# New order of loads and products in the first chunks, and a second accumulation bank for layers 1 and 2

### What is the reference?

```python
x = jnp.stack([tbl_f[ids[:, f]] for f in range(32)], axis=1)    # (512, 32, 16)
x0 = h = x
for i in range(3):
    z = (x0[:, :, None, :] * h[:, None, :, :]).reshape(B, F * G, E)
    y = relu(einsum('oc,bce->boe', W[i], z) + b[i][None, :, None])   # 128 outputs
    if i != 2:
        x_keep, h = y[:, :64, :], y[:, 64:, :]
    else:
        x_keep, h = y, y
    xs.append(x_keep)
s = jnp.sum(jnp.concatenate(xs, axis=1), axis=2)                 # (512, 256)
t = relu(concatenate([s, dense_ctx], axis=1) @ W_top1 + b_top1)
t = relu(t @ W_top2 + b_top2)
return t @ W_top3
```

### What does the change do?

The two halves of chunk 0's x_pair are issued by SyncE and ScalarE, one each. SyncE issues chunk 1's store, then its x_rep and x_rot, then its x_pair. In the list of steps, chunk 2's layer 0 comes after the first step of chunk 1's layer 1, no longer after the second. Where ScalarE empties the banks is read from a table, `OUTPUTS`. Layers 1 and 2 take one bank for even chunks and another for odd ones, so a bank is awaited two chunks back. The dense features are transposed before the warming transposes, of which there are 56 instead of 64, and rounded and split before the first products.

```diff
-BUSY = 64
+BUSY = 56
 FIRST = ([(1, 0, k) for k in range(GROUPS)] + [(2, 0, 0), (0, 1, 0)] + [(2, 0, k) for k in range(1, GROUPS)]
-         + [(1, 1, 0), (1, 1, 1), (0, 2, 0), (1, 1, 2), (1, 1, 3)])
+         + [(1, 1, 0), (0, 2, 0)] + [(1, 1, k) for k in range(1, GROUPS)])
...
-RELU2, SUM01, SUM2 = 3, 1, 4
+SUM01, SUM2 = 1, 4
+
+def outputs():
+    at = {(0, c): PLACE[1, c, 0] for c in range(CHUNKS)}
+    at |= {(1, c): PLACE[2, c - 1, GROUPS - 1] if c >= 2 else PLACE[2, c, 0] for c in range(CHUNKS)}
+    at |= {(2, c): PLACE[2, c + 1, 0] if c else PLACE[1, 1, 1] for c in range(CHUNKS - 1)}
+    return at
...
+        banks = [[acc[0], acc[0]], [spare, acc[1]], [x_bank, acc[2]]]
...
+        def load_half(eng, c, k, a):
+            rows = x_dram[c, ROT * a + GROUP * k:ROT * a + GROUP * (k + 1), :]
+            eng.dma_start(x_pair[HALF * a:HALF * (a + 1), c % 2, GROUP * k:GROUP * (k + 1), :],
+                          rows.unsqueeze(0).to_broadcast([HALF, GROUP, N])).then_inc(xp_here[c % 2][k], 16)
...
             store_x(sp, 0)
-            for c in range(2):
-                for k in range(GROUPS):
-                    load_pair(c, k)
+            sp.wait_ge(x_stored[0], 32)
+            for k in range(GROUPS):
+                load_half(sp, 0, k, 0)
+            store_x(sp, 1)
+            sp.wait_ge(start_done, 1)
+            load_x0(sp, 1)
+            for k in range(GROUPS):
+                load_pair(1, k)
...
+            act.wait_ge(dense_turned, 1)
+            nc.scalar.activation(dense_high[:], dense_bank[0:COPIES * EMBED, :], ACT.Copy).then_inc(dense_rounded, 1)
+            act.wait_ge(x_stored[0], 32)
+            for k in range(GROUPS):
+                load_half(act, 0, k, 1)
             act.wait_ge(small_here, 16 * SMALL)
...
             for n, step in enumerate(PLAN):
-                if step.layer and step.k == 0:
-                    layer_out(step.layer - 1, step.chunk)
-                    if step is STEPS[1, 0, 0]:
-                        store_x(act, 1)
-                        load_x0(act, 1)
-                for chunk in range(CHUNKS):
-                    if n == PLACE[2, chunk, GROUPS - 1] + RELU2:
-                        layer_out(2, chunk)
+                for layer, chunk in OUTPUTS:
+                    if OUTPUTS[layer, chunk] == n:
+                        layer_out(layer, chunk)
...
             def open_bank(pair):
-                if pair is OPENS[pair.layer, pair.chunk] and pair.chunk:
-                    pe.wait_ge(kept_out[pair.layer], pair.chunk)
+                used = pair.chunk if pair.layer == 0 else pair.chunk - 1
+                if pair is OPENS[pair.layer, pair.chunk] and used > 0:
+                    pe.wait_ge(kept_out[pair.layer], used)
...
             pe.wait_ge(w_ready, 2)
+            turn_dense()
             for _ in range(BUSY):
```

More of the change, by code:

```diff
@@ L97 @@
 PLACE = {(step.layer, step.chunk, step.k): n for n, step in enumerate(PLAN)}
-RELU2, SUM01, SUM2 = 3, 1, 4
+SUM01, SUM2 = 1, 4
[4 more added lines that the diff above has]
+    return at
+OUTPUTS = outputs()
 def behind():
@@ L244, in wait_made, with bank_of @@
             eng.wait_ge(z_made, step.group)
+        def bank_of(pair):
+            return banks[pair.layer][pair.chunk % 2]
+        def load_half(eng, c, k, a):
+            rows = x_dram[c, ROT * a + GROUP * k:ROT * a + GROUP * (k + 1), :]
+            eng.dma_start(x_pair[HALF * a:HALF * (a + 1), c % 2, GROUP * k:GROUP * (k + 1), :],
+                          rows.unsqueeze(0).to_broadcast([HALF, GROUP, N])).then_inc(xp_here[c % 2][k], 16)
         def store_x(eng, c):
@@ L274, in load_pair @@
                 for a in range(2):
-                    rows = x_dram[c, ROT * a + GROUP * k:ROT * a + GROUP * (k + 1), :]
-                    sp.dma_start(x_pair[HALF * a:HALF * (a + 1), c % 2, GROUP * k:GROUP * (k + 1), :],
-                                 rows.unsqueeze(0).to_broadcast([HALF, GROUP, N])).then_inc(xp_here[c % 2][k], 16)
+                    load_half(sp, c, k, a)
             sp.wait_ge(gather_done[0], 16 * GATHERS)
@@ L396, in sum_components @@
                                         kept.rearrange("p (b e) -> p b e", b=ROWS), AX.X, ALU.add).then_inc(made, 1)
+            dve.wait_ge(dense_rounded, 1)
+            nc.vector.scalar_tensor_tensor(
+                out=dense_parts[:], in0=dense_high[:].bitcast(F32), scalar=signs[0:COPIES * EMBED, 2:3],
+                in1=dense_bank[0:COPIES * EMBED, :], op0=ALU.mult, op1=ALU.add).then_inc(dense_ready, 1)
             dve.wait_ge(first_copied, 1)
@@ L416, in _ @@
                         sum_components(chunk, kept2[:], sum2, kept_out[2], sum2_made)
[L417 to L421, removed]
             def split_top(rounded, count, full, high, low, done):
@@ L468, in squares, with relu @@
                 nc.scalar.activation(zl_high[:], zl_full[:], ACT.Copy).then_inc(last_high, 1)
-            def relu(dst, layer, half=None):
+            def relu(dst, bank, layer, half=None):
                 rows = slice(None) if half is None else slice(HALF * half, HALF * (half + 1))
-                return nc.scalar.activation(dst, acc[layer][rows, :], ACT.Relu, bias=bias[rows, layer:layer + 1])
+                return nc.scalar.activation(dst, bank[rows, :], ACT.Relu, bias=bias[rows, layer:layer + 1])
             def layer_out(layer, chunk):
+                bank = banks[layer][chunk % 2]
                 closes = CLOSES[layer, chunk]
@@ L484, in layer_out @@
                         act.wait_ge(sum2_made, chunk)
-                    relu(kept2[:], 2).then_inc(kept_out[2], 1)
+                    relu(kept2[:], bank, 2).then_inc(kept_out[2], 1)
                     return
@@ L494, in layer_out @@
                 h = h1 if layer == 0 else h2[chunk % 2]
-                relu(h[0:HALF, :], layer, 1)
-                relu(h[HALF:P, :], layer, 1).then_inc(h_ready[layer], 1)
-                relu(kept01[HALF * layer:HALF * (layer + 1), chunk % 2], layer, 0).then_inc(kept_out[layer], 1)
+                relu(h[0:HALF, :], bank, layer, 1)
+                relu(h[HALF:P, :], bank, layer, 1).then_inc(h_ready[layer], 1)
+                relu(kept01[HALF * layer:HALF * (layer + 1), chunk % 2], bank, layer, 0).then_inc(kept_out[layer], 1)
             act.wait_ge(sym_made, 1)
@@ L519, in _ @@
                     high_part(pair)
[L520 to L523, removed]
             act.wait_ge(top_here, 16 * TOPS)
@@ L558, in unsplit @@
                 for i in range(2):
-                    op = nc.tensor.matmul(acc[pair.layer][:], w_direct[:, first + i], products_of(pair)[:, i],
+                    op = nc.tensor.matmul(bank_of(pair)[:], w_direct[:, first + i], products_of(pair)[:, i],
                                           start=i == 0 and pair is OPENS[pair.layer, pair.chunk],
@@ L616, in _ @@
                     split(pair)
-                if step is STEPS[1, 1, 0]:
-                    turn_dense()
             pe.wait_ge(dense_ready, 1)
```

### Where does the old version spend its time?

How to read it: one execution, slowest core, us unless ns; L and a number is a source line. 1 busy time by engine, 2 the same in 40 slices (tenths; PEclk the granted TensorE clock), 3 DMA queues, 4 the chain that set the end, 5 groups by cost and what they waited for, 6 DMA issues and landing times.

```text
span 570.4 us, 3875 instructions
## 1 busy us (share of the span) xinstructions
PE 526.1 (92%) x1362; PEld 255.9 (45%) x1362; DVE 359.9 (63%) x212; ACT 135.6 (24%) x193; POOL 191.6 (34%) x162
## 2 busy tenths in 40 slices
PE   2986079699999999999999999999999999999998
PEld 2632034345454544445454545454544445454445
DVE  1243157393949586776949393939495876857642
ACT  1111014312314041414131222213040414130313
POOL 5770072635160707061524334251703030300000
PEclk9988769989999999999999999999999999999999
DMA  6799898279697969697969797796968595540100
GB/s 220 144 187 212 194 263 177 57 201 200 154 230 155 224 146 226 143 230 151 229 141 227 152 239 162 188 214 148 225 149 228 135 236 132 131 94 9 71 0 1
DMA packets 33588, 94.46 MB, mean 166 GB/s; under 512 B 7889, under 2 KB 15057, under 8 KB 25122
## 3 DMA queue, kind: packets, MB, share of 16 engines
q1 hardware_dynamic: 26402, 91.47, 67.3%
q0 software_dynamic: 4096, 1.06, 1.6%
q10 hardware_dynamic: 3072, 1.70, 1.4%
HBM read 92.04 MB, written 2.10 MB: 165 GB/s over the span
## 4 chain that ended last, share of the span: by engine, by line
PE 84%; DMA 8%; POOL 3%; DVE 2%; ACT 1%; issue 1%; ACTq 1%; SPq 0%; DVEq 0%
PE acc L559 74%; PE acc L570 7%; DMA x_rot<-x_scratch 4%; POOL gathered L313 3%; DMA x_scratch<-gathered 2%; DMA gathered<-in_table,rows_all 2%; PE acc L580 1%; DVE z L378 1%; PE acc L575 1%; ACT h L472 0%; DMA row<-in_row 0%; DVE z L366 0%; ACTq L259 0%; PE h L580 0%; ACT kept L472 0%
## 5 line engine op out<-in xcount | busy, mean ns | idle before, releaser
L559 PE MATMUL acc<-z,w_direct 128*128 128x512 f32 x1024 | 451.3, 601 | 31.2 <-DVE z L378 25.7
L559 PEld LDWEIGHTS acc<-z,w_direct 128*128 128x128 f32 x1024 | 196.5, 193 | 276.6 <-issue 243.3
L378 DVE TENSOR_TENSOR z<-h,x_pair 128x2048 f32<-128x2048 f32 (+1 forms) x65 | 144.9, 2250 | 141.3 <-ACT h L472 135.2
L326 POOL TENSOR_TENSOR z_low<-z,z_high 128x1024 fp32r<-128x1024 f32 x30 | 70.2, 2361 | 260.8 <-ACT z_high L458 260.8
L313 POOL DMA_INDIRECT gathered<-in_table,rows_all x128 | 121.1, 946 | 40.7 <-issue 36.0
L378 DVE TENSOR_TENSOR z<-h_odd,x_pair 128x2048 f32<-128x2048 f32 x32 | 72.2, 2279 | 8.8 <-ACT h_odd L472 8.8
L378 DVE TENSOR_TENSOR z<-h_even,x_pair 128x2048 f32<-128x2048 f32 x32 | 72.2, 2279 | 5.2 <-ACT h_even L472 5.2
L472 ACT ACTIVATE h<-acc,columns 64x512 f32<-64x512 f32 x32 | 20.8, 652 | 221.0 <-PE acc L570 215.5
L458 ACT ACTIVATE z_high<-z 128x1024 fp32r<-128x1024 f32 x30 | 30.1, 1049 | 72.4 <-DVE z L366 72.4
L472 ACT ACTIVATE kept<-acc,columns 64x512 f32<-64x512 f32 (+1 forms) x48 | 32.8, 683 | 54.6 <-PE acc L559 53.8
L366 DVE TENSOR_TENSOR z<-x_rep,x_rot 128x2048 f32<-128x2048 f32 x15 | 34.2, 2280 | 16.6 <-DMA x_rot<-x_scratch 16.6
(11 more groups left out here) (119 smaller groups left out, 116.4 us busy)
## 6 DMA issues: line engine op xcount, KB each, us to landing
x_pair<-x_scratch SPq DMA_DIRECT2D x128, 512.0 KB, 6.8
x_rot<-x_scratch SPq DMA_DIRECT2D x56, 256.0 KB, 5.2
x_rep<-x_scratch SPq DMA_DIRECT2D x14, 256.0 KB, 5.0
w_direct<-in_W SPq DMA_DIRECT2D x2, 1024.0 KB, 8.9
gathered<-in_table,rows_all POOLq DMA_INDIRECT x128, 7.1
x_scratch<-gathered SPq DMA_DIRECT2D x30, 64.0 KB, 9.3
x_rot<-x_scratch ACTq DMA_DIRECT2D x4, 256.0 KB, 18.2
x_pair<-in_W_top SPq DMA_DIRECT2D x2, 512.0 KB, 4.3
```

The costliest lines, as they stand in the source:

```text
L326: nc.gpsimd.tensor_tensor(z_low[:, slot_of(pair)], products_of(pair), z_high[:, slot_of(pair)].bitcast(F32), ALU.subtract).then_inc(low_po ...
L378: nc.vector.tensor_tensor(z[:, step.group % Z_SLOTS, first:end], h[:].unsqueeze(1).to_broadcast([P, end - first, N]), x_pair[:, chunk % 2, ...
L559: op = nc.tensor.matmul(acc[pair.layer][:], w_direct[:, first + i], products_of(pair)[:, i], start=i == 0 and pair is OPENS[pair.layer, pa ...
```

### How fast was the old version?

| | |
|---|---|
| measured time, median of 3 | 572.45 us (571.4 to 572.52) |
| profiled execution | 572.41 us, span 570.4 us |
| PE busy | 526.1 us (92%) |
| VectorE, ScalarE, GpSimd busy | 359.9, 135.6, 191.6 us |
| DMA | 94.46 MB, mean 166 GB/s |
| mean granted clock of TensorE | 0.976 |

### What happened to the run time?

Faster: a run takes 2.4% less time than it did.

The changed kernel takes 557.99 us (556.83 to 558.91, 4 runs) against 571.92 us for the kernel before in the same series: ratio 0.9757, 95% interval 0.9731 to 0.9784, or 13.9 us less. The forecast was 559 us, range 552 to 567.

The account below looks back on a forecast made before the run. The prediction took TensorE to bound the kernel, with gains only in the first 120 us and waits on a bank: 16.9 + 5.4 - 9 = 13.3 us less, 559 us, range 552 to 567.

Parts of the forecast that it names:

- The new wait: TensorE, after the first product of chunk 1's layer 1: should wait some 9 us for chunk 2's layer 0.
- The term for the banks: Layers 1 and 2: second banks remove TensorE's two waits for ScalarE to empty a bank, 5.4 us.
- eight fewer warming transposes against four dense ones: Start of the kernel, on TensorE: this exchange of transposes gives almost nothing.
- The first term: Chunk 1's layer 0: x_rep and x_rot issued ahead of x_pair make TensorE's wait of 16.9 us disappear.
- the 1 to 2 us that I forecast: Loads of chunk 0: its two halves on two queues may bring the first chunk in 1 to 2 us sooner.

### Why was the prediction right, and which of its steps were not?

**The main cause: the load order.** The kernel before had one wait of 16.9 us on TensorE, since VectorE stood for the x_rot of chunk 1 while products with their data present were next in its list. The change issues x_rep and x_rot ahead of x_pair, in the same queue. With that order alone put into the kernel before, it took 563.6 us instead of 572.6, ratio 0.9846 (0.98 to 0.9892), and the step that had waited started at 58.1 us instead of 74.8. This is 9 of the 13.9 us. In the kernel after, the product of chunk 1's layer 0 starts at 54.3 us instead of 69.0.

**How x_rot came to be late.** I said that its loads shared the DMA engines with 4.2 MB of x_pair at 228 GB/s. Both had been issued from 43.33 us on, each from its own queue. The trace of before from 46 to 69 us says how they shared (queue, packets, MB, share of 16 engines):

```profile
q1 hardware_dynamic: 880, 3.93, 74.7%
q10 hardware_dynamic: 720, 1.31, 24.4%
```

q10 carried x_rep and x_rot from ScalarE, q1 the x_pair from SyncE. The numbers of packets are near each other, but those of q1 were 2.5 times as large (3.93 MB / 880 = 4.5 KB against 1.31 MB / 720 = 1.8 KB), so x_rot's queue got a quarter of the bytes. x_rot, last issued at 46.07 us, landed 22.88 us later. In the kernel after, ahead in one queue, the same four loads were issued from 42.4 to 44.3 us and landed 3.3 to 5.0 us after their issue, by 49.3 us at the latest, where I had forecast 51; those of the next chunk took up to 8.00 us. No run kept the second queue and only held x_pair back, so order and queue are shown together, not each by itself. The Trainium skill, "DMA: Bandwidth & Descriptors", section "Queues, rings and completion order", says that an engine takes turns between queues packet by packet; the two counts agree with turns by packets rather than by bytes.

**The new wait was sized well.** I expected x_rot of chunk 2 at about 81 us, behind 2.4 MB, and a wait of 9 us: VectorE started on it at 81.09 us and TensorE waited 8.5 us. With one quarter of chunk 2's x_pair moved behind it, the product started at 76.9 us, TensorE waited 5.6 us, and the kernel took 556.2 us. So the bytes in front of x_rot do set that wait, though the median fell by 1.8 us only and the wait by 2.9. The store of chunk 2's rows, which all loads of chunk 2 wait for, I had put behind x_pair's end at about 69 us. It was issued at 51.4 us, took 17.8 us behind x_pair and landed at 69.2 us, so it added almost nothing to the sum. Issuing it ahead of x_pair was not tried.

**The term for the banks was mis-sized in its cause.** The kernel before waits 5.4 us on kept, that is for ScalarE to empty a bank, and I put all of it to the second banks. With one bank per layer in the kernel after, only 2.9 us of those waits came back, and the kernel took 561.8 us instead of 558.0. With two banks and chunk 2's layer 0 put back behind the second step of chunk 1's layer 1 (the old list of steps), none came back, but TensorE waited 3.9 us at the same place for chunk 2's h, and the kernel took 561.2 us. With both undone it took 561.4 us. The list and the banks clear one and the same place, the outputs of chunk 2's layer 0 and chunk 1's layer 1 just before chunk 2's layer 1, and in the traces either one undone brings a wait back there. By time this is clear for the list (560.6 to 562.4 us against 556.8 to 558.9) and less so for the banks (558.9 to 563.3) and for both together (557.7 to 562.5). Together they are worth about 3 us of the median.

**A term was missing: the clock after a wait.** I counted waits as idle time alone. These windows stand at the end of the long wait in the kernel before and of the new one in the kernel after; the third number from the right is the granted clock:

```profile
70.00:76.00 6.00, 1.16 (x2) 0.64 (x3) 6.00 (x5) 2.27 (x3) 3.49 (x2) 0.50 0.91 206
84.00:90.00 6.00, 3.70 (x5) 1.64 (x6) 6.00 (x5) 1.99 (x3) 5.30 (x3) 0.50 1.01 223
```

0.50 is the 1.2 GHz level. The 16 matmuls behind the wait of 16.9 us took 9.65 us, and behind the wait of 8.5 us 8.95 us; at full clock 16 take 7.13 us. So this loss moved with the wait, 2.5 us before and 1.8 after. The Trainium skill, "TensorE: Matmul & The Clock Gate", section "HAM oscillation — how this bites in real kernels", describes matmuls that begin at the lower clock because TensorE had waited for a transfer; these traces agree.

The loss at the next place, chunk 2's first product of layer 1, did go away. Its 48 matmuls up to the next layer 0 took 20.3 us in all three traces where TensorE had waited 0.5 us there, the kernel after among them. They took 22.0 to 23.0 us in all five where it had waited 2.1 us or more: 22.0 in the kernel before (4.6 us), with one bank per layer (2.1) and with both undone (4.2), 22.5 with the load order alone (4.7), 23.0 with the old list (3.9). So such a wait cost 1.7 to 2.7 us beyond itself, and one bank per layer costs 2.9 us of waits and 1.7 of clock in its trace.

**A cost at the start that did not reach the end.** I said that eight fewer warming transposes against four dense ones give almost nothing. The dense ones wait for their load until 12.8 us, where the kernel before began at 10.6 us, and layer 1 of chunk 0 started 5.6 us later, at 36.7 us. Not all of that is the change's: in four other traces with the dense work first it started between 33.0 and 36.3 us, and with the load order alone, whose steps up to there are those of the kernel before, at 34.7 us against 31.1, at a lower granted clock (0.63 against 1.00 from 26 to 31 us). With the dense transposes behind the warming ones that layer started at 33.3 us, and the kernel took 558.4 us against 558.0. So the start is not on the path: chunk 1's loads wait for gathers and earlier loads.

**Why the sum held.** 16.9 + 5.4 - 9 gave 13.3 us and 13.9 were measured. Between the two profiled executions the span fell by 14.0 us (570.4 to 556.4), and TensorE's own times add up to it. Its waits on products fell by 9.4 us (25.7 to 16.3), where I had 7.9; 1.7 of it is a wait in chunk 0 that went away. Its waits on kept fell by 5.4, the wait before its first matmul grew by 2.2, and its busy time fell by 1.4 (526.1 to 524.7). The first term and the new wait were right in their mechanism. That the parts I left out nearly cancel is luck.

**What stays open.** The load order alone leaves the kernel at 563.6 us; with one bank and the old list, but chunk 0 loaded by two queues and the dense work early, it is at 561.4. The 2.2 us between them have overlapping intervals. The two queues are a possible reason: chunk 1's x_rep was issued at 41.73 us in the kernel after, 43.33 in the kernel before and 43.67 with the load order alone, about the 1 to 2 us that I forecast. But over the six traces with two queues that time varies from 40.8 to 43.1 us, and no run undid the two queues alone, so this is only argued.

### What carries over to other kernels?

When one engine works through a fixed list, look for the item that waits for data while the items behind it have theirs, and issue its load ahead of larger ones whose data are needed later; here a queue of its own did not protect the small load from the large one beside it. Removing one wait in a start bound by transfers moves it down the chain to the next load: add up the bytes in front of that one before booking the gain. A wait of 2 to 5 us on TensorE may cost about 2 us more than its length, since the matmuls behind it may run at the lower clock (1.7 to 2.7 us at one place of this kernel).

### What did the runs show of the hardware?

- Of two queues that had work for 23 us, the one with the smaller packets (1.8 KB against 4.5 KB) moved 1.31 of 5.25 MB.
- Two stores of 64 KB behind 4.2 MB in one queue landed 16.9 and 17.8 us after their issue.
- Before chunk 2's layer 1, waits of 2.1, 3.9, 4.2, 4.6 and 4.7 us in five traces were all followed by a stretch at a granted clock of 0.50, and 48 matmuls took 22.0 to 23.0 us instead of 20.3.
- Elsewhere the clock's answer to waits of the same length differed. Behind a wait of 3.9 us before chunk 0's layer 2, eight matmuls took 5.37 us in the kernel after and 3.67 with the old list of steps. Behind a wait of 3.6 us in the kernel with one bank per layer and the old list, 16 took 7.13 us, at the full clock. What decides between these cases was not tried.
